# First propagation pass: row indices read from the on-chip tile, weights and bulk copies queued behind the id loads

### What does this kernel compute?

```python
def step(h, _):
    msgs = h[edge_src] * edge_weight[:, None]
    agg = jax.ops.segment_sum(msgs, edge_dst, num_segments=N_NODES)
    return (1.0 - ALPHA) * agg + ALPHA * x, None
h, _ = jax.lax.scan(step, x, None, length=10)
x = _layernorm(x + h)
...
# self, msg and node MLPs over x, edge_attr and the edges, then
x = _layernorm(x + gnn(x))
```

### Which lines change?

GpSimd's first pass reads its indices straight from `first_row_t`; the DRAM table, its write, its wait and its fourteen reads are gone. ScalarE's queue waits for the loads of `src`, `dst` and `edge_weight` before its first issue. The `idx` counts of later passes are lowered by one pass.

```diff
-    first_rows = dram("first_rows", [NP], i32)
 ...
         def _(sp):
-            sp.wait_ge(first_ready, 1)
-            sp.dma_start(line(first_rows), first_row_t[:, :]).then_inc(first_written, 16)
-            sp.wait_ge(first_written, 16)
-            for b in range(2):
-                sp.dma_start(idx[b][:, :], line(first_rows)[:, b * U:(b + 1) * U]).then_inc(idx_loaded[b], 16)
-
 ...
             for g in range(GROUPS):
-                if g + 2 < GROUPS:
-                    fill_idx(0, (g + 2) // 2, g % 2, first_rows)
                 store_sums(0, 0, g // 2, g % 2)
 ...
         def _(pool):
+            def gather_first(g):
+                for t in range(U):
+                    pool.indirect_dma_start(got[g % 2][:, t, :], None, A["x"][:, :],
+                                            OFF(ap=first_row_t[:, g * U + t:g * U + t + 1], axis=0)).then_inc(gathered[g % 2][t // CH], 16)
+
             def gather_group(table, s, i, b):
-                pool.wait_ge(idx_loaded[b], 16 * (PAIRS * s + i + 1))
+                pool.wait_ge(idx_loaded[b], 16 * (PAIRS * (s - 1) + i + 1))
 ...
+            pool.wait_ge(first_ready, 1)
             for g in range(GROUPS):
                 if g >= 2:
                     pool.wait_ge(scanned, U * (g - 1))
                     pool.wait_ge(xw_ready, g - 1)
-                gather_group(A["x"][:, :], 0, g // 2, g % 2)
+                gather_first(g)
 ...
         def _(act):
+            act.wait_ge(src_loaded, 32)
+            act.wait_ge(in_loaded, 96)
             for m in MLPS:
```

More of the change, by code:

```diff
@@ L219, in build_program @@
         names = """const_pads const_zeros const_all prep first_ready graph_ready src_loaded in_loaded weights_loaded
-            weights_mm weights_scaled weights_ready copied first_written ids_written eq_before_ps before_done before_kept
+            weights_mm weights_scaled weights_ready copied ids_written eq_before_ps before_done before_kept
             add_rows_written node_rows_written scaled0 xw_ready scaled scanned carry_ps carry_ready carry_added
@@ L228, in build_program @@
         (const_pads, const_zeros, const_all, prep, first_ready, graph_ready, src_loaded, in_loaded,
-         weights_loaded, weights_mm, weights_scaled, weights_ready, copied, first_written, ids_written,
+         weights_loaded, weights_mm, weights_scaled, weights_ready, copied, ids_written,
          eq_before_ps, before_done, before_kept, add_rows_written, node_rows_written, scaled0, xw_ready,
```

### What did one profiled run look like?

One profiled execution on the slowest core, in us unless ns is written; L12 is line 12 of the kernel. 1 busy time (PEld: TensorE's weight loads), 2 busy tenths in 40 slices (PEclk: granted clock), 3 DMA queues, 4 the chain that ended last, 5 costly groups with the idle time before them and its releaser, 6 DMA issues. The chain is left out here.

```text
span 8214.2 us, 73646 instructions
## 1 busy us (share of the span) xinstructions
PE 2704.7 (33%) x11024; PEld 1969.5 (24%) x11024; DVE 4020.3 (49%) x11951; ACT 1100.9 (13%) x2510; POOL 6050.4 (74%) x5912
## 2 busy tenths in 40 slices
PE   5653200000000000000000111489766665666698
PEld 1110000000000000000000011377655555555576
DVE  7866533333333333333333565477433333334588
ACT  0000000000000000000000000245323222222344
POOL 5777777777777777777777777774777777776676
PEclk9855555555555555555555555555555566565555
DMA  3323222222222222222222222343222222222343
GB/s 98 114 73 65 60 48 51 52 54 53 48 53 48 53 56 50 50 51 53 52 49 53 52 49 62 82 113 101 45 36 36 36 36 36 36 36 30 73 96 86
DMA packets 630815, 477.18 MB, mean 58 GB/s; under 512 B 364276, under 2 KB 503892, under 8 KB 630206
## 3 DMA queue, kind: packets, MB, share of 16 engines
q0 software_dynamic: 233648, 193.41, 16.9%
q1 hardware_dynamic: 389016, 249.67, 10.3%
q10 hardware_dynamic: 7990, 32.53, 1.2%
HBM read 280.39 MB, written 213.90 MB: 60 GB/s over the span
## 5 line engine op out<-in xcount | busy, mean ns | idle before, releaser
L644 POOL DMA_INDIRECT got<-run_sums,idx x3920 | 3782.8, 965 | 1221.4 <-issue 1196.2
L1044 DVE SCALAR_TENSOR_TENSOR sums<-sums,same,got 128x64 f32<-128x64 f32 x3920 | 1119.3, 286 | 529.2 <-DVE got L1116 174.8
L1114 DVE TENSOR_TENSOR got<-got,weight 128x256 f32<-128x256 f32 x882 | 375.1, 425 | 1874.1 <-DMA got<-run_sums,idx 1874.0
L1446 PE MATMUL ps<-sums,carry_sel 128*128 128x64 f32 x20 | 6.9, 447 | 3660.6 <-DVE sums L1044 3660.6
L1446 PEld LDWEIGHTS ps<-sums,carry_sel 128*128 128x128 f32 x20 | 5.0, 310 | 3663.7 <-DVE sums L1044 2153.4
L716 POOL DMA_INDIRECT aggr_src<-xw,m_add x392 | 654.7, 1670 | 181.1 <-issue 120.0
L1533 PEld LDWEIGHTS ps<-mean_h,xw 128*128 128x128 f32 x3136 | 598.2, 293 | 145.8 <-issue 145.8
L788 ACT ACTIVATE xw<-xw 128x1792 f32<-128x1792 f32 x14 | 23.5, 1682 | 4539.5 <-DMA xw<-xp 4539.5
L1533 PE MATMUL ps<-mean_h,xw 128*128 128x1 f32 x3136 | 607.0, 323 | 0.0
L703 POOL DMA_INDIRECT xw<-x,m_src x392 | 392.8, 1002 | 222.3 <-issue 118.5
L644 POOL DMA_INDIRECT got<-in_x,idx x392 | 393.9, 1005 | 173.8 <-issue 118.8
(11 more groups left out here) (199 smaller groups left out, 5856.9 us busy)
## 6 DMA issues: line engine op xcount, KB each, us to landing
run_sums<-sums SPq DMA_DIRECT2D x980, 128.0 KB, 2.1
got<-run_sums,idx POOLq DMA_INDIRECT x3920, 2.6
xw<-x SPq DMA_DIRECT2D x98, 256.0 KB, 2.7
hot_src<-src_hi_rows ACTq DMA_DIRECT2D x28, 448.0 KB, 3.7
xw<-xp SPq DMA_DIRECT2D x14, 896.0 KB, 7.2
x<-sums SPq DMA_DIRECT2D x14, 896.0 KB, 4.5
aggr_src<-xw SPq DMA_DIRECT2D x49, 256.0 KB, 2.3
xw<-edge_attr SPq DMA_DIRECT2D x196, 64.0 KB
```

Of the source, the lines that this page charges most:

```text
L644: pool.indirect_dma_start(got[b][:, t, :], None, table, OFF(ap=idx[b][:, t:t + 1], axis=0)).then_inc(gathered[b][t // CH], 16)
L1044: V.scalar_tensor_tensor(sums[b][:, t, :], prev, same[:, ds(g * U + t, 1)], got[b][:, t, :], ALU.mult, ALU.add).then_inc(scanned, 1)
L1114: V.tensor_tensor(rows_c, rows_c, bc(weight9[:, at], D), ALU.mult).then_inc(scaled, 1)
```

### How long did it take before?

| | |
|---|---|
| median time, 3 runs | 8208.84 us (8208.32 to 8209.45) |
| the profiled execution's own time | 8215.9 us |
| its span | 8214.2 us |
| GpSimd busy in the span | 6050.4 us (74%) |
| VectorE busy in the span | 4020.3 us (49%) |
| VectorE busy in 57 to 100 / 100 to 200 / 200 to 300 us | 39.28 / 98.89 / 97.49 us |
| VectorE busy in 300 to 400 / 400 to 500 us | 81.78 / 70.15 us |
| GpSimd busy in 15 to 57 / 100 to 200 us | 0.00 / 77.50 us |
| share of the DMA engines in 0 to 15 / 15 to 57 / 100 to 200 us | 0.21 / 0.56 / 0.30 |
| all of GpSimd's first-pass waits for indices | 54.6 us, one wait |
| all of VectorE's first-pass waits for gathered rows | 71.4 us, 38 waits, 68.4 of them after 278 us |

### What happened to the run time?

New time over old: 0.9963, so close to no change.

| kernel | median time, us | runs | ratio to before, 95% interval |
|---|---|---|---|
| before | 8209.15 (8206.13 to 8213.09) | 6 | |
| with the change | 8179.91 (8175.19 to 8182.4) | 6 | 0.9963 [0.9952, 0.9974] |

A forecast was written before the change was run, and what follows sets the result against it. From group 6 on, GpSimd's gathers set the first pass's pace, with VectorE deciding when they start: 11 + 219 = 230, plus 8 us of stall, 238. That is 40 us earlier, shaded to 38: 8171 us, range 8158 to 8189.

The forecast's parts named there:

- GpSimd's much earlier start was not the gain: First pass: GpSimd starts up to 53 us earlier, but saturated VectorE's way to group 6 decides the gain.
- The ids now land at about 11 us: Start of VectorE's work: id loads land at about 11 us, against 56.12 before; 11 + 219 = 230 to group 6.
- Both engines had run level: At group 6's start before the change: VectorE's scan released its gathers at 278.35 us, so neither engine was ahead.
- The stall of 8 us: First gathers beside the big copy: VectorE waits 8 us for rows, so group 6 starts at 238 us.
- brings nothing: Later passes: the dropped index loads never held GpSimd up, so losing them gains no time.

### Why was the prediction right in its time and wrong in four of its terms?

The measured time, 8179.91 us against 8209.15 before, lies inside the forecast range of 8158 to 8189, and the gain of 29.2 us is three quarters of the forecast 38.

**The main cause is that the ids reach VectorE 27 us earlier.** The prediction said that GpSimd's much earlier start was not the gain, that VectorE is saturated beside the histogram and that its start decides. This held. VectorE's first work on the ids moved from 56.12 to 28.93 us and its 3.0 us wait for first rows went: 30 us. GpSimd's own start moved by 46.9 us, from 58.98 to 12.10, and of that only 36.0 was left at the seventh group of 28 columns, from which on GpSimd sets the pace; the second pass began 36.5 earlier. With the indices taken from the chip alone, the ids as late as before, the kernel took 8207.7 us, no less than before, and 7 less with as many GpSimd instructions put back as the change takes out. With the bulk queue's wait alone it took 14.1 us less: VectorE began at 28.01 us, but GpSimd, its indices still going through DRAM, began only at 31.09 and was 8 us ahead in place of 24, so VectorE waited 4.8 us for first rows and another 15.1 for rows that the bulk copy held up. Both parts are needed: the wait brings the ids forward, the tile on the chip lets GpSimd be ahead when they come.

**"The ids now land at about 11 us" failed.** They landed at 28.93, and `src`, the first of them, at 11.44 and not near 6. The step took the slow loads for a matter of company alone, weights and copy beside them. Company was 27 us of it. But left alone, the queue moved 24 GB/s at 6.4% of 16 engines, that is through one engine, some 8 us for each of three loads of 127 rows. With the loads cut into 112 and 15 rows the ids landed at 6.45 us. The Trainium skill (DMA: Bandwidth & Descriptors, section Why a DMA increments its semaphore by 16 and not by 1) says that a transfer is split over the largest number of engines, up to 16, that divides the outermost size of both its sides, and gives 127 partitions as the case of one; the measured share of one engine agrees. The late ids cost the forecast 18 us.

**"Both engines had run level" failed, in the kernel's favour.** It rested on one gather at 278.35 us whose releaser the trace inferred to be VectorE's scan, taken for the first of the seventh group. Counted, it was gather 165 of the 168 that come ahead of that group, with the usual 0.30 us gap before it. The group began at 283.91 us, 6.4 us after the scan that it needs. GpSimd was still the later engine there, so its earlier start added those 6 us to VectorE's 30: 36.0 at the seventh group.

**The stall of 8 us, allowed for gathers beside the bulk copy, was right as a mechanism and wrong for this kernel.** VectorE waited for no gathered row before the seventh group. The copy of `edge_attr` did slow the gathers, to 7.3 packets in a microsecond from 23.7, for 17 us. But as the last id came 17 us after `src`, GpSimd had a lead of 23.6 us at VectorE's first sum, and the stretch passed inside it. Where the ids came at 6.45 us and the lead was 8.6 us, VectorE waited 15.8 us, twice the allowance. The two errors belong together: late ids were what paid for the copy.

**That the loss of the later index loads "brings nothing" left out what it costs.** Taking 28 waits and increments out of GpSimd's program ahead of its loop over the later passes, and putting one wait in, made two of the later passes 2.9 and 3.3 us longer (503.8 to 506.7 and 503.9 to 507.2). With as many instructions put back the two passes took 503.7 and 503.2, and the kernel 8173.34 us, 34.6 less than before.

The sum as it was made gave 40 us. With the measured terms: 30 from VectorE's start and its first wait, 6 from GpSimd having been the later engine, 0 for the stall, 6 given back in later passes: 30, against 29.2 measured. That the forecast came near owes much to misses that offset each other: 18 us too many for the ids and 6 for the later passes, against 14 too few for the stall and for the engines' order.

### What carries over to other kernels?

When two engines run nose to tail, a head start for one is worth only the slack of the other: find which start decides, and check who is later by counting instructions to the hand-over, not by one inferred releaser. Look at a slow load's share of the DMA engines before blaming its neighbours alone: here it was one sixteenth, and cutting 127 rows into 112 and 15 did by itself (30.4 us saved) what the whole change did. After an edit ahead of a hardware loop, compare the passes that follow the loop's return, for a change of 0.4% can lose a sixth of itself there.

### What did the runs show of the hardware?

- A load of 127 rows of 1568 B took some 8 us on one engine at 24 GB/s; writes of 128 such rows took 2.2 to 2.9 us to land. With nothing else running, the busy share was 6.4% of 16 engines.
- A bulk copy from DRAM to DRAM starves gathers without stopping them. Beside copies that moved 2.4 to 3.9 MB in 8 to 13 us, the gathers' queue moved 7.3 to 8.3 packets in a microsecond, against 23.7 without. The copy's packets were large (113 for 3.88 MB, against 1 KB each for the gathers'); that their size is the reason no run shows. The slowdown isn't in GpSimd's issue times, which stayed at 0.94 to 1.3 us; only the packets and VectorE's waits show it.
- Where GpSimd's loop goes back, the next gather came 2.3 to 2.5 us later with 27 instructions fewer ahead of the loop, the one after it another 0.6 to 0.8 us later, and ten or eleven more packets passed in the queue of instructions (141 or 142 against 131). The Trainium skill (Runtime: NRT & Kernel Launch, section Instruction fetch mechanics) says that a taken branch to a place outside the pages now loaded waits for a DMA to fetch it; five packets of that queue in the 14 us around the return, where the kernel before and the padded one had two, agree. Which engine's packets they were the trace doesn't say.
